# The experts' products as three float16 products, with a shorter setup and a scatter straight into the output

**Trace summary.** The page is one execution under the profiler, slowest core; times in us unless marked ns, Lnnn a source line. Parts: engine busy times, 40 slices in busy tenths (PEclk is TensorE's granted clock), DMA queues, the critical chain, the costliest instruction groups (busy, mean ns, idle before and its releaser), DMA issues. The chain is left out here.

```text
span 3364.7 us, 87950 instructions
## 1 busy us (share of the span) xinstructions
PE 2898.0 (86%) x34420; PEld 2092.7 (62%) x34420; DVE 2329.5 (69%) x3345; ACT 2071.5 (62%) x2759; POOL 1296.3 (39%) x723
## 2 busy tenths in 40 slices
PE   3599999999999999963458999999999999999566
PEld 1266666666666666642334677777777777777565
DVE  6466666666666666658875788888878888887401
ACT  1377777777777777732334666666667766666211
POOL 6122222222222222223420555555555555555211
PEclk9699999999999999985769999999999999999688
DMA  1333333333333333330014111111111111110234
GB/s 38 80 76 77 77 77 79 79 79 76 78 79 79 80 80 79 72 104 0 0 31 194 60 49 49 49 49 49 56 42 57 56 51 55 51 49 16 78 121 132
DMA packets 138185, 225.69 MB, mean 67 GB/s; under 512 B 22391, under 2 KB 98968, under 8 KB 136505
## 3 DMA queue, kind: packets, MB, share of 16 engines
q1 hardware_dynamic: 135257, 215.00, 22.4%
q0 software_dynamic: 2528, 5.12, 0.5%
HBM read 119.59 MB, written 22.21 MB: 42 GB/s over the span
## 5 line engine op out<-in xcount | busy, mean ns | idle before, releaser
L2276 POOL TENSOR_TENSOR probs_lo<-probs,probs_hi 125x896 f16<-125x896 f32 x384 | 735.7, 1916 | 658.7 <-ACT probs_hi L2095 658.7
L2089 ACT ACTIVATE probs<-shifted,mask_bias 125x896 f32<-125x896 f32 x384 | 400.2, 1042 | 404.3 <-DVE shifted L2136 380.0
L1043 DVE TENSOR_REDUCE maxima<-psum 112x1 f32<-112x496 f32 (+1 forms) x1024 | 510.1, 544 | 169.8 <-PE psum L822 166.2
L1147 POOL TENSOR_TENSOR kc<-kc,krs 128x1536 f32<-128x1536 f32 x64 | 220.4, 3444 | 745.8 <-ACT krs L980 745.8
L2200 DVE CUSTOM_DVE_ANT_0 masked<-psum,bias_row 128x1500 bf16<-128x1500 f32 x224 | 385.4, 1720 | 168.9 <-PE psum L1944 160.5
L1991 PE MATMUL psum<-rows_hi,probs_hi 125*128 125x129 f16 x2688 | 478.3, 221 | 19.3 <-DVE resid L2144 8.4
L1995 PE MATMUL psum<-rows_hi,probs_lo 125*128 125x129 f16 x2688 | 477.1, 221 | 0.0
L1993 PE MATMUL psum<-rows_lo,probs_hi 125*128 125x128 f16 x2688 | 476.3, 220 | 0.0
L2136 DVE TENSOR_TENSOR shifted<-psum,shift 125x896 f32<-125x896 f32 x384 | 417.5, 1087 | 47.8 <-PE psum L1976 47.0
L996 ACT ACTIVATE probs<-psum 124x896 f32<-124x896 f32 x384 | 355.2, 925 | 134.5 <-PE psum L808 134.5
L2095 ACT ACTIVATE probs_hi<-shifted,mask_bias 125x896 f16<-125x896 f32 x384 | 394.3, 1027 | 0.0
(11 more groups left out here) (377 smaller groups left out, 5539.0 us busy)
## 6 DMA issues: line engine op xcount, KB each, us to landing
key_stack<-key_hi SPq DMA_DIRECT2D x512, 96.0 KB
key_stack<-key_lo SPq DMA_DIRECT2D x256, 96.0 KB
rows<-in_ctx_dram SPq DMA_DIRECT2D x32, 750.0 KB
bias_row<-bias_scratch SPq DMA_DIRECT2D x32, 750.0 KB, 4.1
rows_raw<-in_ctx_dram SPq DMA_DIRECT2D x96, 248.0 KB
w<-in_L_ffn_w_dram SPq DMA_DIRECT2D x16, 1024.0 KB, 7.7
q_hi_scratch<-q_stage_hi SPq DMA_DIRECT2D x4, 1792.0 KB, 5.7
q_lo_scratch<-q_stage_lo SPq DMA_DIRECT2D x4, 1792.0 KB, 10.1
```

Source lines behind the costliest of these rows:

```text
L1043: last = v.tensor_reduce(k.maxima[:, m, c:c + 1], k.bank(maxima_bank(m, b), (0, TT), hi - lo, lo), AX.X, ALU.max)
L2089: a.activation(k.probs[j % 2][0:CH1, :, :].rearrange("p h c -> p (h c)"), src, ACT.Exp, bias=bias, scale=SCALE1 / (UP * UP)).then_inc(p_do ...
L2276: g.tensor_tensor(k.probs_lo[j % 3][:, :], k.probs[j % 2][0:CH1, :, :].rearrange("p h c -> p (h c)"), k.probs_hi[j % 3][:, :], ALU.subtrac ...
```

**Starting point.**

- measured time, median of 3: 3364.88 us (3364.66 to 3365.03)
- the profiled execution: 3366.79 us, its span 3364.7 us
- PE, DVE, ACT, POOL busy: 86%, 69%, 62%, 39% of the span
- mean granted TensorE clock: 0.943
- expert products, both kinds (L2501, L2513): 49.8 and 56.6 us, 256 matmul instructions each
- gelu of 128 x 448 (L2530): 32 of 545 ns
- difference of 128 x 448, float16 out (L560, VectorE): 626 ns
- 128 x 1536, float32 to float16, ScalarE (L2058); difference to float16, VectorE (L2181): 1469 ns; 2834 ns
- copy `bv_cols` (L532, VectorE): 19.8 us, one instruction of 224 columns
- `key_stack` memsets (L500, L506, GpSimd): 4 of 10.0 to 10.3 us
- bytes moved, 3150 to 3180 us (zero fill, weights of two experts): about 152 GB/s
- last expert product ends; first row gathered: about 3337 us; 3338 us

**Task.**

```python
# 32 sequences of 56 tokens of 256 features; a context of 1500 rows of 128 features for each
x = x + tanh(g_xattn[0]) * L0_xattn(layernorm(x), ctx, ...)     # 16 heads of 16; keys normed; last 16 rows apart
x = x + tanh(g_ffn[0])   * L0_ffn(layernorm(x), ...)            # fp8-rounded gate, up and down products
x = x + tanh(g_xattn[1]) * L1_xattn(layernorm(x), ctx, mask, ...)
x = x + tanh(g_ffn[1])   * L1_ffn(layernorm(x), w_gate, w1, w2)

def L1_ffn(h, w_gate, w1, w2):          # 1792 tokens, 8 experts, capacity 224
    gates = softmax(h @ w_gate)         # [1792, 8]
    expert, top = argmax(gates), max(gates)
    place = number of earlier tokens of the same expert; kept = place < 224
    rows[expert, place] = h             # [8, 224, 256], empty places are zero
    y = gelu(rows @ w1) @ w2            # w1 [8, 256, 1024], w2 [8, 1024, 256], float32
    return top * y[expert, place] where kept, else 0
```

**Patch.** In `setup`, the row statistics are computed before the wait for the weights. The constant rows of `key_stack` come from a small tile by two transfers in place of memsets, the first context rows are loaded while the queries are made, and the end of the block waits no longer for the stacked queries. `moe_route` scatters raw rows with four more words (mean, 1/deviation, weight, token number), works in two halves, first copies `resid` to the output, and splits the weights of experts 0 and 1. In `moe_experts`, weights and rows are split on chip into a float16 high part (ScalarE) and low part (VectorE), every float32 product is three float16 products, the split of expert e+2's weights stands behind the gelu of expert e, and each finished tile is scattered straight to its tokens in the output. `moe_combine` is gone. Removed lines of the routing and expert functions, which stand above, are left out here.

```diff
-    k.resid = sb("resid", [TT, NT, D])
+    k.rows_all = sb("rows_all", [TT, NT, ROW])
+    k.resid = k.rows_all[:, :, 0:D]
     k.ident = sb("ident", [P, P])
...
+def load_rows(k, sp, batch):
+
+    for b in range(3):
+        sp.dma_start(k.rows_raw[:, 4 * b:4 * b + 4, :],
+                     k.i["ctx"][bass.ds(batch, 1), b * STEP0:b * STEP0 + SPAN0, :].rearrange(
+                         "o (c p) d -> p (o c) d", p=CH0)).then_inc(k.rows_loaded, 16)
+    sp.dma_start(k.rows_d[:, :], k.i["ctx"][bass.ds(batch, 1), MAIN:KEYS, :].rearrange("o p d -> p (o d)")
+                 ).then_inc(k.rows_loaded, 16)
+
...
+            sp.wait_ge(consts, 4)
+            for n in range(2):
+                sp.dma_start(k.key_stack[n][PARTS:P, :, :, :].rearrange("p m b c -> p (m b) c"),
+                             k.tail_row[PARTS:P, :].unsqueeze(1).to_broadcast([P - PARTS, 3 * HPAIRS, BANK])
+                             ).then_inc(tails, 16)
+
             for h in range(2):
+                if h == 1:
+                    sp.wait_ge(q_full, 8)
+                    load_rows(k, sp, 0)
                 sp.wait_ge(q_read, 4 * (h + 1))
                 for p in range(4):
                     for part, src in enumerate((k.q_hi, k.q_hi, k.q_lo)):
                         sp.dma_start(k.q_stack[32 * part:32 * part + 32, 4 * h + p, :],
-                                     src[32 * p:32 * p + 32, h, :]).then_inc(stacked, 16)
-            sp.wait_ge(stacked, 16 * 3 * HPAIRS)
+                                     src[32 * p:32 * p + 32, h, :]).then_inc(k.q_stacked, 16)
+            sp.wait_ge(tails, 32)
 
         @block.gpsimd
...
+            g.memset(k.tail_row[PARTS:P, :], 0.0).then_inc(consts, 1)
+            g.wait_ge(consts, 1)
+            g.memset(k.tail_row[PARTS:PARTS + 2, SPAN0:BANK], UP * UP).then_inc(consts, 1)
+            g.wait_ge(consts, 2)
+            g.memset(k.tail_row[PARTS:PARTS + 1, SPAN0:BANK], 0.0).then_inc(consts, 1)
+            g.wait_ge(consts, 3)
+            g.memset(k.tail_row[PARTS:PARTS + 1, 0:SPAN0], UP * UP).then_inc(consts, 1)
             for n in range(2):
-                tail = k.key_stack[n][PARTS:P, :, :, :]
-                g.memset(tail, 0.0).then_inc(consts, 1)
+                g.wait_ge(consts, 4 + n)
                 g.memset(k.q_diag[n][PARTS:P, :, :, :], 0.0).then_inc(consts, 1)
-                g.wait_ge(consts, 2 + 5 * n)
-                g.memset(k.key_stack[n][PARTS:PARTS + 2, :, 2, SPAN0:BANK], UP * UP).then_inc(consts, 1)
-                g.wait_ge(consts, 3 + 5 * n)
-                g.memset(k.key_stack[n][PARTS:PARTS + 1, :, 2, SPAN0:BANK], 0.0).then_inc(consts, 1)
-                g.memset(k.key_stack[n][PARTS:PARTS + 1, :, :, 0:SPAN0], UP * UP).then_inc(consts, 1)
-            g.wait_ge(consts, 10)
 
         @block.vector
...
+            v.wait_ge(ld_x, 32)
+            norm.statistics(v, chain)
...
-            v.wait_ge(ld_x, 32)
-            norm.vector(v, chain)
-
-            v.wait_ge(ld_small, 16 * 14)
+            norm.rows(v, chain)
+
             v.wait_ge(pe_small, 1)
             v.tensor_scalar(k.lnwb[:, :], k.bank(4, (0, P), 6), UP, None, ALU.mult).then_inc(small_ready, 1)
...
             g.memset(k.ksq[:, 0:2, SPAN0:BANK], 0.0).then_inc(consts, 1)
-            for n in range(2):
+            def ones_columns(n):
                 g.memset(k.values[n][:, :, :].rearrange("p j (h s) -> p (j h) s", s=VW)[:, :, HD0:VW], 1.0
                          ).then_inc(consts, 1)
+
+            ones_columns(0)
+            for n in range(2):
...
             blocks(0)
+            g.wait_ge(k.q_stacked, 16 * 3 * HPAIRS)
             diagonal(0, 0)
+            ones_columns(1)
+            g.wait_ge(consts, CONSTS + 1)
             for h in range(2):
...
+    (k.w1_hi, k.w1_lo) = ([sb(f"w1_{x}{n}", [P, DK, FF], F16) for n in range(3)] for x in ("hi", "lo"))
+    (k.w2_hi, k.w2_lo) = ([sb(f"w2_{x}{n}", [P, FC, D], F16) for n in range(3)] for x in ("hi", "lo"))
...
+def weights_hi(k, a, e):
+    par, to = e % 2, e % 3
+    for w, hi, loaded in ((k.w1, k.w1_hi, k.w1_loaded), (k.w2, k.w2_hi, k.w2_loaded)):
+        a.wait_ge(loaded[par], 16 * (e // 2 + 1))
+        a.activation(hi[to][:, :, :], w[par][:, :, :], ACT.Identity, scale=W_UP).then_inc(k.w_hi_done, 1)
+def weights_lo(k, v, e):
+    par, to = e % 2, e % 3
+    for n, (w, hi, lo) in enumerate(((k.w1, k.w1_hi, k.w1_lo), (k.w2, k.w2_hi, k.w2_lo))):
+        v.wait_ge(k.w_hi_done, 2 * e + n + 1)
+        v.scalar_tensor_tensor(out=lo[to][:, :, :], in0=w[par][:, :, :], scalar=W_UP, in1=hi[to][:, :, :],
+                               op0=ALU.mult, op1=ALU.subtract).then_inc(k.w_lo_done, 1)
...
+                         k.empty_row[:, :].unsqueeze(1).to_broadcast([P, SLOTS // P, ROW])).then_inc(filled, 16)
+            sp.dma_start(k.out.rearrange("(t b) s d -> (b s) t d", b=2), k.resid[:, :, :]).then_inc(k.out_kept, 16)
             for par in range(2):
                 load_expert(k, sp, par, par, k.w1_loaded, k.w2_loaded)
+            sp.wait_ge(scattered, 16 * NT)
+            for q in range(GROUPS):
+                sp.dma_start(k.slots[:, 4 * q:4 * q + 4, :], k.dispatch[q * GC:(q + 1) * GC, :].rearrange(
+                    "(t p) d -> p t d", p=TT)).then_inc(k.rows_in[q], 16)
...
+            g.wait_ge(filled, 32)
             for t in range(NT):
+                if t % HALF_T == 0:
+                    g.wait_ge(indices, t // HALF_T + 1)
                 g.indirect_dma_start(k.dispatch, bass.IndirectOffsetOnAxis(ap=k.put_i[:, t:t + 1], axis=0),
...
+            def route(h):
+                half = slice(h * HALF_T, (h + 1) * HALF_T)
...
+                v.wait_ge(logits_full, h + 1)
+                step(v.tensor_reduce(m(k.m_max), grid(logits_bank(h)), AX.X, ALU.max))
+                v.tensor_tensor(e(k.logits), grid(logits_bank(h)), each(k.m_max), ALU.subtract).then_inc(shifted, 1)
+                chain.mark(v.tensor_copy(k.rows_all[:, half, MEAN_AT], k.moments[:, half, 0]))
+                chain.mark(v.tensor_copy(k.rows_all[:, half, RSTD_AT1], m(k.rstd)))
+                chain.mark(v.tensor_copy(k.rows_all[:, half, TOKEN_AT].bitcast(I32), m(k.token_i)))
...
+            v.wait_ge(k.out_kept, 16)
+            for h in range(2):
+                route(h)
+            for e in range(2):
+                weights_lo(k, v, e)
...
+    TURN_BEHIND = {0: 1, 2: 2, 4: 3}
+    def turned_bank(c):
+        return k.bank(6 + c, (0, P), GC)
+    def hidden_bank(f):
+        return k.bank(f // 2, (0, P), CAP, (f % 2) * CAP)
     with nc.Block() as block:
         @block.sync
         def _(sp):
+            for e in range(2, EXPERTS):
+                sp.wait_ge(k.w_lo_done, 2 * (e - 2) + 2)
+                load_expert(k, sp, e % 2, e, k.w1_loaded, k.w2_loaded)
+        @block.gpsimd
+        def _(g):
+            rows = k.out.rearrange("b s d -> (b s) d")
+            for t in range(NT):
+                g.wait_ge(mixed, t + 1)
+                g.indirect_dma_start(rows, bass.IndirectOffsetOnAxis(ap=k.slots[:, t, TOKEN_AT:ROW].bitcast(I32),
+                                                                     axis=0),
+                                     k.slots[:, t, 0:D], None, bounds_check=TOK - 1, oob_is_err=False
+                                     ).then_inc(out_done, 16)
+            g.wait_ge(out_done, 16 * NT)
         @block.tensor
         def _(pe):
+            def turn(q):
+                at_least(pe, x_lo_done, DK * q)
+                for t in range(4 * q, 4 * q + 4):
+                    pe.wait_ge(normalised, t + 1)
+                    for c in range(DK):
+                        last = pe.transpose(turned_bank(c)[:, (t % 4) * TT:(t % 4 + 1) * TT],
+                                            k.normed[:, t, c * P:(c + 1) * P], k.ident[0:TT, 0:TT])
+                last.then_inc(turned, 1)
+            turn(0)
+            for e in range(EXPERTS):
+                w, rows = e % 3, slice(e * CAP, (e + 1) * CAP)
+                pe.wait_ge(k.w_lo_done, 2 * e + 1)
+                pe.wait_ge(x_lo_done, DK * (e // 2 + 1))
+                for f in range(FC):
+                    if f % 2 == 0 and e > 0:
+                        pe.wait_ge(gelu_done, 4 * (e - 1) + f // 2 + 1)
+                    terms = [(wt[w][:, c, f * P:(f + 1) * P], x[:, c, rows]) for c in range(DK)
+                             for wt, x in ((k.w1_hi, k.x1_hi), (k.w1_lo, k.x1_hi), (k.w1_hi, k.x1_lo))]
+                    for n, (wt, x) in enumerate(terms):
+                        last = pe.matmul(hidden_bank(f), wt, x, start=(n == 0), stop=(n == len(terms) - 1))
+                    if f % 2 == 1:
+                        last.then_inc(h_full, 1)
+                pe.wait_ge(k.w_lo_done, 2 * e + 2)
+                at_least(pe, mixed, 2 * (e - 1))
+                for half in range(2):
+                    part = slice(half * TT, (half + 1) * TT)
                     for f in range(FC):
```

(240 more changed lines are left out.)

194 lines of the change are left out of this document (70 added, 124 removed).

**Outcome.** Run time went down by 2.9%.

The new kernel takes 3267.07 us (median of 4, 3265.24 to 3268.54) against 3364.77 us before (3361.12 to 3365.03). The ratio is 0.9712, with a 95% interval of 0.9695 to 0.9729.

A forecast was written before the change was run, and what follows sets the result against it. TensorE was held not to be the limit in two stretches around the expert products, and transfers to bound the expert stage; 3364.9 - 45 - 12 - 21 - 11 = 3276 us, range 3248 to 3300 us.

The forecast's parts named there:

- setup: Start of the kernel: without memsets and with earlier statistics, normalised rows come about 35 us sooner; 45 us booked in all.
- experts: Expert stage with read-back: 106 us, bound by transfers, some 12 us shorter than before.
- gather and combining at the end: End of the kernel: the 16 gathers and the combining go, 28 us become about 7, 21 us saved.
- routing, scatter, read-back: Before the experts: half the scatter hides behind routing and finer row transfers start sooner, 11 us saved.
- earlier context rows and the shorter end of the block: Part of the setup's 45 us: these two give about 10 us.
- the transfer bound: Experts: an expert's 2.1 MB at 150 to 180 GB/s takes 12 to 14 us, so transfers bound the stage.
- the products: Experts on TensorE: three float16 matmuls cost about 0.33 us against 0.44 us, 77 us in all.
- The slower outcome: Experts' 768 float16 matmuls at clock 0.50, setup's saving moved into the context-row wait: about 3392 us; chance of slower 0.03.

**Why the prediction was right in sum and wrong in one step.**

The forecast was 3276 us, in a range of 3248 to 3300; measured are 3267.1 us, 97.7 us below the 3364.8 us of before. The largest cause is the setup, 41.4 us by the end of the attention: 33.7 us of it are the GpSimd memsets taken out (with them alone put back the kernel took 3300.72 us), the rest is the new order of statistics and loads. 21.4 us are the shorter expert stretch, since three float16 products need less of TensorE's time than one in float32; with float32 products in the otherwise new kernel that stretch took 108.85 us instead of 82.5. 24.5 us are the gather and the combining at the end, which became 6.9 us from 31.4, and 12.1 us net are routing and read-back. The last two are differences between the two traces; no run changed them alone.

| step | predicted | measured |
|---|---|---|
| setup | 45 | 41.4 (44.1 at the first context rows) |
| experts | 12 | 21.4 |
| gather and combining at the end | 21 | 24.5 |
| routing, scatter, read-back | 11 | 10.6 - 7.9 + 9.4 = 12.1 |
| sum | 89 | 99.4 (profiled executions) |

**Setup: right, and by the cause named.** The prediction held that memsets beside VectorE's work, and the statistics taken late, delay the normalised rows by 35 us. The first row normalised began at 57.19 us before and at 22.01 after, 35.2 us sooner. The copy that took 19.84 us takes 0.28. With only the memsets put back it took 18.7 us again. The Trainium skill, page "SBUF — State Buffer", section "SBUF: two separate sides", says that of VectorE in a two-port mode and GpSimd, whichever starts first has a shared pair of ports for its whole instruction, and the other is blocked. The trace of before agrees that the copy was blocked: it began at 24.61 us, 0.6 us behind a memset, and ended at 44.45. But it did not get its turn when that memset ended at 34.0; it ended only 0.1 us after the next one (33.99 to 44.32).

Of the 10 us booked for earlier context rows and the shorter end of the block, 8.9 came: TensorE turned the first context rows at 76.16 us instead of 120.24, 44.1 us sooner. At the end of the attention 41.4 were left. That stretch took 3031.4 us here, 3028.7 before, and 3027.5 to 3028.5 in four variants with the same setup and attention, so the 2.7 us lost there are no term of the setup, and their cause stays open. Part of the gain was paid for in the queue: the four transfers of the context rows were issued from 57.06 to 65.45 us, ahead of the last twelve that stack the queries, which went out from 65.5 to 73.0 us although the last query was ready at 60.70.

**Experts: the step that failed is the transfer bound.** The prediction took the highest rates seen before, 150 to 180 GB/s, for what the transfers can do, put 12 to 14 us on an expert's 2.1 MB, and let the engines wait for them. Those rates were averages over 20 us, set by demand: the loads waited for TensorE, 13 us an expert. Shorter windows of the trace before show it, one with the load of an expert under way and one behind it (issued at 3242.78 us, the next at 3255.74):

```profile
3245.00:3250.00 5.00, 5.00 (x27) 4.72 (x26) 0.00 (x0) 1.64 (x3) 0.00 (x0) 1.00 1.02 381
3251.50:3255.50 4.00, 4.00 (x20) 3.30 (x19) 0.00 (x0) 0.00 (x0) 0.00 (x0) 1.00 0.00 0
```

The transfers ran at 381 GB/s and then stood still until the next expert's products had ended. After, 2.1 MB an expert came every 10.2 us, at up to 247 GB/s over 20 us, and TensorE was busy 82.45 of 82.5 us:

```profile
3176.00:3258.50 82.50, 82.45 (x792) 81.46 (x791) 57.14 (x73) 55.82 (x82) 15.21 (x14) 0.98 0.51 171
```

In the first 2.8 us of the stretch the transfers ran at 365 GB/s. With a fourth float16 product the part from the end of attention on was 26.1 us longer, just the price of the 256 matmuls; with two products the stretch took 68.2 us and the transfers reached 276 GB/s. The prediction had put the products at 77 us (its 0.33 us for three matmuls of 256 columns, and 7/8 of that at 224, give 79), and that was nearly the stretch: 8 x (4.60 + 5.24) = 78.7 us, 2.3 us of transpositions, and 1.5 us at the start, where the first sixteen matmuls, behind an idle stretch, ran at the clock's lower level (granted clock 0.50), 0.19 us apart. ScalarE and VectorE, 56 and 57 us busy, had slack. The prediction's 106 us counted from the reads behind the scatter, so the read-back stands in them too. Counted that way, up to the last product, it was 120.4 us before and 91.4 after.

**End: right.** The prediction let 28 us become 7. Of the 31.4 us behind the last product, 20 were sixteen gathers issued one by one; two scatters, their landing and one weighted add are left, 6.9 us. The prediction's 28 was short by 3.4 because it took the last product to end at about 3337 us. It ended at 3333.3; the copy and the store of the last expert's rows lay between it and the first gather at 3337.67.

**Routing and scatter: the sum was right by luck, for a loss in it was missed.** 11 us were booked; 20.0 us of gain less 7.9 us of loss came out at 12.1. The routing to the first scatter got 10.6 us shorter, and the read-back, now in four parts, with the transposition of the first rows 9.4 us. But the scatter's sixteen issues went from 19.8 to 27.7 us. The four VectorE instructions that make the low parts of the first weights, 8.89 us, held one issue of GpSimd for 8.87 us. With these instructions moved behind the scatter, no issue took more than 1.1 us, and the kernel took 3262.03 us; of these 5.0 us less, 2.3 lie behind the attention, since the rows then wait for the same instructions. In a kernel with float32 products and no splits, the issues took 19.8 us as well.

**The slower outcome**, 3392 us, would have needed TensorE at the lower level of its clock all through the experts, and a setup that gave nothing. The clock stayed at 1.00 in the windows from 3180 to 3240 us, and TensorE had no idle time there. The terms given for it, 48 us in the experts and 45 in the setup, make 3369 us and not 3392.

**The sum** of 3276 came within 9 us of the measured time, with errors that partly cancel: 9.4 us of gain were missing in the experts, 3.5 at the end and 1.1 in the routing, while the setup was booked 3.6 us too high.

**What float16 itself brings** is less than the total suggests: with float32 products in the otherwise new kernel it took 3282.86 us, 15.8 us more, while its expert stretch is 26.3 us longer (108.85 against 82.5) and its scatter 7.9 us shorter. These two make 18.4; the difference to 15.8 lies in the stages before, which took less in its profile. The other 82 us (3364.8 - 3282.9) come from the setup, the routing and the end.

**What to carry to other kernels.**

A transfer rate read while the loads wait for the compute is a demand, not a limit; to bound a stage by it, look at windows short enough to lie inside a transfer, or for a stage where the loads are late. Keep long GpSimd memsets away from VectorE's copies and scalings, and VectorE's long operations with two inputs on chip away from indirect transfers: here each held the other for 5 to 20 us, and the cost showed as one absurdly long instruction on the one that waited. Where three float16 products replace one in float32, look at whether ScalarE and VectorE can split the operands behind the matmuls, and where the first split, which nothing hides, falls.

**What the runs showed of the hardware that was not expected.**

- A GpSimd issue of an indirect transfer was held for 8.87 us over four VectorE instructions in a row (8.89 us together, two inputs on chip), not only for the one under way. It went on 0.8 us after the last of them.
- In the other direction the holding went by kind of instruction. In the kernel before, beside the memset of 45.70 to 55.71 us, VectorE's row statistics of 112 x 256 kept their 0.40 us each, while a scaling of 16 columns begun at 50.92 us took 4.83 us and so ended with the memset. A scaling of 64 columns begun at 16.94 us took 5.84 us and ended with the memset of 12.40 to 22.73 us. A copy of 224 columns was held over two memsets in a row, 19.84 us.
- With the same sizes and the same queue, one core's transfers went from 183 to 276 GB/s over 20 us where loads were asked for faster. Inside a load they ran at about the same rate in both kernels: 381 GB/s from 3245 to 3250 us before, 365 GB/s from 3175.9 to 3178.7 us after.
